# Wavelet attention and int8 feed-forward block on 8 cores: constant matrix in 7 operations, filler matmuls, first blocks in halves, weight slabs held back

### Which function is being tuned?

```python
qkv = query @ W_qkv.T + b_qkv                    # only q and v are used
cq = _haar_wavedec(q, M)                         # M = 3 levels along the sequence
cv = _haar_wavedec(v, M)
for j in range(M):
    prod.append(cq[j] * wq * (cv[j] * wv))
prod.append(cq[M] * cv[M])
a = prod[0]
for d in prod[1:]:
    a = _haar_idwt_step(a, d)
out = a.transpose(0, 2, 1, 3).reshape(B, L, D) @ W_out.T + b_out
x = _layernorm(x + out)
x = _layernorm(x + ffn(x))                       # (silu(x Wg') * (x Wu')) Wd', weights int8 / 127
```

### What does the change do?

The Haar matrix is built in 7 operations: GpSimd clears 64 columns and sets two diagonals in them; VectorE makes the other columns out of these with 5 small operations (the square of the columns takes their sign away, sums and differences of the halves give the coarser levels). TensorE gets filler matmuls (128x512, on a tile of ones, into bank 3, results unused): 12 ahead of the first `haar_mm`, 5 or 6 at four later places. Blocks 0, 2 and 3 are computed in halves of 256 tokens, so that each half waits for two of its four tiles, and halves are put between the `haar_mm` of tiles 1 to 7. Slab 1 is issued right after the diagonals and slabs 2 to 7 once x tile 4 has landed. The transforms of tiles 8 to 15 stand two blocks later than before, on all three engines. ScalarE runs one small Copy ahead of its first eviction.

```diff
--- before.py
+++ after.py
@@ -120,6 +120,7 @@
     qb = at16("t_q", o_t + 4096, 4 * TG)
     pr = at16("t_p", o_t + 8192, 2 * 1024)
     haar = at16("t_haar", o_t + 12288, 128)
+    ones = at16("t_ones", o_h + 65536, TG)
     assert o_t + 12288 + 256 <= AB
     h3 = h.rearrange("p (c t) -> p c t", t=1024)
     wd3 = wd.rearrange("p (c d) -> p c d", d=D)
@@ -168,7 +169,10 @@
 
     S = nc.alloc_semaphore
     s_memset = S("memset")
+    s_ones = S("ones_tile")
+    s_hdiag = S("haar_diagonals")
     s_haar = S("haar_matrix")
+    s_warm = S("act_table_warm")
     s_alpha = S("alpha")
     s_wfeat = S("wfeat_load")
     s_bias = S("bias_load")
@@ -270,17 +274,9 @@
             e.wait_ge(s_yst[i], 16 * n_st)
 
     def pool_prog(e):
-        e.memset(cons[:, 0:1], EPS).then_inc(s_memset, 1)
-        e.memset(cons[:, 2:3], -0.5).then_inc(s_half, 1)
-
         def slab_load(c):
             e.dma_start(out=slabt(c, 0), in_=wq_d[c]).then_inc(s_slab[2 * c], 16)
             e.dma_start(out=slabt(c, 1), in_=wv_d[c]).then_inc(s_slab[2 * c + 1], 16)
-
-        def haar_diag(n, cols, pattern, off, sign):
-            e.wait_ge(s_haar, n)
-            e.affine_select(out=cols, in_=cols, pattern=pattern, compare_op=ALU.not_equal, fill=sign,
-                            base=-off, channel_multiplier=1).then_inc(s_haar, 1)
 
         def wo_load(kk):
             e.dma_start(out=wo[:, D * kk:D * (kk + 1)], in_=wo_d[kk]).then_inc(s_wo[kk], 16)
@@ -320,17 +316,16 @@
                             op=ALU.add).then_inc(s_dr, 1)
 
         slab_load(0)
-        e.memset(haar, 0.0).then_inc(s_haar, 1)
+        e.memset(cons[:, 0:1], EPS).then_inc(s_memset, 1)
+        e.memset(cons[:, 2:3], -0.5).then_inc(s_half, 1)
+        e.memset(haar[:, 64:128], 0.0).then_inc(s_hdiag, 1)
         for k in range(2):
-            haar_diag(1 + k, haar[:, 64:128], [[-1, 64]], 64 * k, 1.0 - 2.0 * k)
-        for k in range(4):
-            haar_diag(3 + k, haar[:, 32:64], [[-1, 32]], 32 * k, 1.0 - 2.0 * (k % 2))
-        for k in range(4):
-            haar_diag(7 + k, haar[:, 0:32].rearrange("p (s g) -> p s g", g=16), [[0, 2], [-1, 16]], 32 * k, 1.0)
-        for k in range(4):
-            haar_diag(11 + 2 * k, haar[:, 0:16], [[-1, 16]], 32 * k + 16, 1.0)
-            haar_diag(12 + 2 * k, haar[:, 16:32], [[-1, 16]], 32 * k + 16, -1.0)
-        for c in range(1, NCH):
+            e.wait_ge(s_hdiag, 1 + k)
+            e.affine_select(out=haar[:, 64:128], in_=haar[:, 64:128], pattern=[[-1, 64]], compare_op=ALU.not_equal,
+                            fill=1.0 - 2.0 * k, base=-64 * k, channel_multiplier=1).then_inc(s_hdiag, 1)
+        slab_load(1)
+        e.wait_ge(s_x[4], 16)
+        for c in range(2, NCH):
             slab_load(c)
         for kk in range(NCH):
             wo_load(kk)
@@ -371,6 +366,10 @@
             down_residual(pair, 1)
 
     def tensor_prog(e):
+        def keep_busy(n):
+            for _ in range(n):
+                e.matmul(pb[3], ones[:, 0:128], ones, start=True, stop=True, skip_group_check=True)
+
         def haar_mm(t):
             e.wait_ge(s_cast, t + 1)
             for i in range(2):
@@ -383,20 +382,40 @@
                                   start=True, stop=True, skip_group_check=True)
                 mm.then_inc(s_hm, 1)
 
-        def proj(b):
+        def proj_part(b, si):
             c, u = BLOCKS[b]
             e.wait_ge(s_hev, 8 * (u + 1))
-            for si in range(2):
-                e.wait_ge(s_slab[2 * c + si], 16)
-                if b >= 2:
-                    if si == 0:
-                        e.wait_ge(s_q, 4 * (b - 1))
-                    else:
-                        e.wait_ge(s_pv, 2 * (b - 1))
-                for kk in range(8):
-                    mm = e.matmul(pb[2 * (b % 2) + si], slabt(c, si)[:, 128 * kk:128 * (kk + 1)],
-                                  xh[:, u // 2, kk, TG * (u % 2):TG * (u % 2 + 1)],
-                                  start=(kk == 0), stop=(kk == 7))
+            e.wait_ge(s_slab[2 * c + si], 16)
+            if b >= 2:
+                if si == 0:
+                    e.wait_ge(s_q, 4 * (b - 1))
+                else:
+                    e.wait_ge(s_pv, 2 * (b - 1))
+            for kk in range(8):
+                mm = e.matmul(pb[2 * (b % 2) + si], slabt(c, si)[:, 128 * kk:128 * (kk + 1)],
+                              xh[:, u // 2, kk, TG * (u % 2):TG * (u % 2 + 1)],
+                              start=(kk == 0), stop=(kk == 7))
+            mm.then_inc(s_proj, 1)
+
+        def proj(b):
+            proj_part(b, 0)
+            proj_part(b, 1)
+
+        def proj_half(b, i, si):
+            c, u = BLOCKS[b]
+            cols = slice(256 * i, 256 * (i + 1))
+            e.wait_ge(s_hev, 8 * u + 4 * (i + 1))
+            e.wait_ge(s_slab[2 * c + si], 16)
+            if b >= 2 and i == 0:
+                if si == 0:
+                    e.wait_ge(s_q, 4 * (b - 1))
+                else:
+                    e.wait_ge(s_pv, 2 * (b - 1))
+            for kk in range(8):
+                mm = e.matmul(pb[2 * (b % 2) + si][:, cols], slabt(c, si)[:, 128 * kk:128 * (kk + 1)],
+                              xh[:, 0, kk, TG * u + 256 * i:TG * u + 256 * (i + 1)],
+                              start=(kk == 0), stop=(kk == 7), skip_group_check=True)
+            if i == 1:
                 mm.then_inc(s_proj, 1)
 
         def wout_mm(t, n, ks):
@@ -431,20 +450,40 @@
                 for n in range(2):
                     wout_mm(t, n, (7,)).then_inc(s_wout, 1)
 
-        e.wait_ge(s_haar, 19)
-        for t in range(4):
-            haar_mm(t)
-        proj(0)
+        e.wait_ge(s_ones, 1)
+        keep_busy(12)
+        e.wait_ge(s_haar, 5)
+        haar_mm(0)
+        keep_busy(5)
+        haar_mm(1)
+        keep_busy(6)
+        proj_half(0, 0, 0)
+        haar_mm(2)
+        keep_busy(5)
+        proj_half(0, 0, 1)
+        haar_mm(3)
+        keep_busy(5)
+        proj_half(0, 1, 0)
+        proj_half(0, 1, 1)
         haar_mm(4)
+        proj_part(1, 0)
         haar_mm(5)
-        proj(1)
+        proj_part(1, 1)
         haar_mm(6)
+        proj_half(2, 0, 0)
+        proj_half(2, 0, 1)
         haar_mm(7)
-        for b in range(2, 16):
+        proj_half(3, 0, 0)
+        proj_half(3, 0, 1)
+        proj_half(2, 1, 0)
+        proj_half(2, 1, 1)
+        proj_half(3, 1, 0)
+        proj_half(3, 1, 1)
+        for b in range(4, 16):
             proj(b)
-            if b in (5, 7, 9, 11):
-                haar_mm(b + 3)
-                haar_mm(b + 4)
+            if b in (7, 9, 11, 13):
+                haar_mm(b + 1)
+                haar_mm(b + 2)
         for c in range(NCH):
             proj(16 + 2 * c)
             proj(17 + 2 * c)
@@ -609,6 +648,8 @@
             e.activation(out=rs[:, L % 2:L % 2 + 1], in_=rs[:, L % 2:L % 2 + 1], func=AF.Exp,
                          bias=0.0, scale=-0.5).then_inc(s_rs, 1)
 
+        e.wait_ge(s_memset, 1)
+        e.activation(out=cons[:, 1:2], in_=cons[:, 0:1], func=AF.Copy, bias=0.0, scale=1.0).then_inc(s_warm, 1)
         for t in range(4):
             haar_evict(t)
         e.wait_ge(s_alpha, 5)
@@ -620,9 +661,9 @@
         haar_evict(7)
         for b in range(2, 16):
             q_evict(b)
-            if b in (5, 7, 9, 11):
-                haar_evict(b + 3)
-                haar_evict(b + 4)
+            if b in (7, 9, 11, 13):
+                haar_evict(b + 1)
+                haar_evict(b + 2)
         e.wait_ge(s_memset, 1)
         for c in range(NCH):
             q_evict(16 + 2 * c)
@@ -960,6 +1001,22 @@
                 e.tensor_tensor(out=xrt(t)[:, TG * n:TG * (n + 1)], in0=pb[_wout_bank(t, n)],
                                 in1=xrt(t)[:, TG * n:TG * (n + 1)], op=ALU.add).then_inc(s_y1, 1)
 
+        def haar_matrix():
+            sq = a1[:, 0:2, :]
+            e.wait_ge(s_hdiag, 3)
+            e.tensor_tensor(out=sq[:, 0], in0=haar[:, 64:128], in1=haar[:, 64:128], op=ALU.mult).then_inc(s_haar, 1)
+            e.wait_ge(s_haar, 1)
+            e.tensor_tensor(out=haar[:, 32:64], in0=sq[:, 0, 0:32], in1=sq[:, 0, 32:64],
+                            op=ALU.subtract).then_inc(s_haar, 1)
+            e.wait_ge(s_haar, 2)
+            e.tensor_tensor(out=sq[:, 1, 0:32], in0=haar[:, 32:64], in1=haar[:, 32:64], op=ALU.mult).then_inc(s_haar, 1)
+            e.wait_ge(s_haar, 3)
+            e.tensor_tensor(out=haar[:, 0:16], in0=sq[:, 1, 0:16], in1=sq[:, 1, 16:32], op=ALU.add).then_inc(s_haar, 1)
+            e.tensor_tensor(out=haar[:, 16:32], in0=sq[:, 1, 0:16], in1=sq[:, 1, 16:32],
+                            op=ALU.subtract).then_inc(s_haar, 1)
+
+        e.memset(ones, 1.0).then_inc(s_ones, 1)
+        haar_matrix()
         for t in range(4):
             cast(t)
         alphas()
@@ -975,8 +1032,8 @@
         inverse(1, 0)
         for c in range(2, NCH):
             for i in range(2):
-                if c < 6:
-                    cast(2 * c + 4 + i)
+                if 3 <= c < 7:
```

(1 more changed line is left out.)

### What did one profiled run look like?

The page is one execution under the profiler, slowest core; times in us unless marked ns, Lnnn a source line. Parts: engine busy times, 40 slices in busy tenths (PEclk is TensorE's granted clock), DMA queues, the critical chain, the costliest instruction groups (busy, mean ns, idle before and its releaser), DMA issues.

```text
span 643.0 us, 10104 instructions; the slowest of 8 cores (641.0 to 643.0 us)
## 1 busy us (share of the span) xinstructions
PE 615.9 (96%) x2912; PEld 280.1 (44%) x2912; DVE 486.0 (76%) x768; ACT 248.7 (39%) x539; POOL 89.6 (14%) x147
## 2 busy tenths in 40 slices
PE   1899999999999999999999999999999999999995
PEld 1445444444444444444444444444444444444442
DVE  1255455667897798988989997888787787799954
ACT  2445423222114545455463112245555555611211
POOL 6910000400001111011100011220100100020111
PEclk9999999999999999999999999999999999999998
DMA  8999996396201952212307021432231231001211
GB/s 204 215 242 217 158 155 88 95 166 135 34 1 56 342 192 105 92 67 77 121 2 118 14 107 59 163 100 99 85 112 66 81 117 66 2 0 47 86 65 67
DMA packets 35238, 67.80 MB, mean 105 GB/s; under 512 B 19184, under 2 KB 19184, under 8 KB 34672
## 3 DMA queue, kind: packets, MB, share of 16 engines
q0 software_dynamic: 13248, 46.14, 28.7%
q1 hardware_dynamic: 21936, 21.01, 12.0%
HBM read 45.12 MB, written 8.39 MB: 83 GB/s over the span
## 4 chain that ended last, share of the span: by engine, by line
PE 89%; DVE 4%; issue 3%; ACT 1%; POOL 1%; DMA 1%; DVEq 0%; POOLq 0%; ACTq 0%
PE pb L472 43%; PE pb L479 18%; PE pb L397 18%; PE pb L404 9%; DVE t_tf L854 1%; PE pb L382 1%; ACT t_xh L585 1%; POOL t_haar L282 1%; DMA t_w<-wgu 1%; DVE t_yb L899 1%; DVE t_bst L794 1%; DVE t_w L825 0%; DVE pb L940 0%; DVE t_hs L874 0%; DVE t_yb L808 0%
## 5 line engine op out<-in xcount | busy, mean ns | idle before, releaser
L472 PE MATMUL pb<-t_x1T,t_w 128*128 128x512 bf16 x768 | 174.6, 379 | 1.6 <-ACT t_sg L675 1.1
L397 PE MATMUL pb<-t_xh,t_slab 128*128 128x512 bf16 x512 | 115.5, 385 | 2.9 <-ACT t_xh L585 2.9
L472 PEld LDWEIGHTS pb<-t_x1T,t_w 128*128 128x128 bf16 x768 | 74.7, 98 | 93.5 <-issue 4.5
L479 PE MATMUL pb<-t_wd,t_h 128*128 128x512 bf16 x384 | 85.5, 379 | 0.0
L397 PEld LDWEIGHTS pb<-t_xh,t_slab 128*128 128x128 bf16 x512 | 50.4, 99 | 64.0 <-issue 6.8
L675 ACT ACTIVATE t_sg<-pb 128x512 f32<-128x512 f32 x96 | 57.1, 595 | 30.0 <-DVE pb L940 30.0
L479 PE MATMUL pb<-t_tf,t_hs 128*128 128x512 bf16 x288 | 65.7, 379 | 1.8 <-DVE t_tf L854 1.3
L472 PE MATMUL pb<-t_tx,t_w 128*128 128x512 bf16 x288 | 66.1, 379 | 0.4 <-issue 0.2
L472 PE MATMUL pb<-t_x1n,t_w 128*128 128x512 bf16 x288 | 66.1, 379 | 0.1
L479 PEld LDWEIGHTS pb<-t_wd,t_h 128*128 128x128 bf16 x384 | 37.6, 98 | 45.3
L404 PE MATMUL pb<-t_wo,t_mix 128*128 128x512 bf16 x256 | 56.6, 379 | 0.0
(11 more groups left out here) (74 smaller groups left out, 698.7 us busy)
## 6 DMA issues: line engine op xcount, KB each, us to landing
t_w<-wgu POOLq DMA_DIRECT2D x24, 768.0 KB, 4.1
t_xr<-xn SPq DMA_DIRECT2D x16, 512.0 KB, 13.5
t_xr<-bout POOLq DMA_DIRECT2D x16, 512.0 KB, 54.6
y<-t_yb SPq DMA_DIRECT2D x15, 512.0 KB, 2.6
t_w<-wgu POOLq DMA_DIRECT2D x24, 256.0 KB, 3.1
t_wd<-wd POOLq DMA_DIRECT2D x4, 1536.0 KB, 9.9
t_slab<-wq POOLq DMA_DIRECT2D x8, 256.0 KB, 17.4
t_slab<-wv POOLq DMA_DIRECT2D x8, 256.0 KB, 19.2
```

What stands on the lines that cost most here:

```text
L397: mm = e.matmul(pb[2 * (b % 2) + si], slabt(c, si)[:, 128 * kk:128 * (kk + 1)], xh[:, u // 2, kk, TG * (u % 2):TG * (u % 2 + 1)], start=(k ...
L472: mm = e.matmul(pb[bank], w[:, 128 * kk:128 * (kk + 1)], x[:, kk, :], start=(opens and kk == 0), stop=(kk == 3), skip_group_check=True)
L479: mm = e.matmul(pb[bank], left[:, c], right[:, c], start=(opens and c == 0), stop=(c == NK - 1), skip_group_check=True)
```

### How fast was the old version?

| | |
|---|---|
| time before, median of 3 | 646.7 us (645.96 to 648.15) |
| the profiled execution's own time | 644.71 us |
| its span | 643.0 us (slowest core, core 1; the cores 641.0 to 643.0) |
| TensorE (PE) busy | 615.9 us, 96% |
| VectorE (DVE), ScalarE (ACT), GpSimd (POOL) busy | 486.0, 248.7, 89.6 us |
| chain that ended last | PE 89%, DVE 4%, issue 3% |
| PE L397, projections, 128x512, 512 of them | 115.5 us busy |
| first slices of PE in 40 (16 us each) | 1, 8, then 9 |
| granted TensorE clock, mean of the cores | 0.996 to 0.999 |

### What did the forecast say?

The prediction took TensorE's input to bound the first 45 us, then TensorE itself. Blocks 0 to 3 ending at 33 instead of 38.5 us gain 5.5 us, less 0.4 us for waits: 641.6 us, range 639.8 to 644.4.

### Faster or slower?

About level: a run takes 0.42% less time than it did.

| | before | after |
|---|---|---|
| time, median | 646.1 us (644.44 to 648.15, 8 executions) | 642.75 us (641.0 to 645.32, 8 executions) |
| ratio after / before | | 0.9958, 95% interval 0.9941 to 0.9974 |
| profiled execution: time, span | 644.71, 643.0 us (core 1) | 642.15, 640.5 us (core 6) |
| spans of the eight cores | 641.0 to 643.0, median of the dies 642.0 and 641.8 | 636.9 to 640.5, median of the dies 637.6 and 638.2 |
| PE busy | 615.9 us | 619.1 us (the fillers among it) |

The change makes the kernel 0.42% faster, by the ratio 2.7 us (0.0042 x 646.1), by the medians 3.35 us. The span of the median core, in the mean over executions, went from 642.0 (the later set) to 638.1 us, a gain of 3.9 us; the slowest core gains less, and the metric is the slowest core.

What follows compares the result with a forecast made beforehand.

Steps and rivals of the forecast that it cites:

- TensorE is short of input in the first 45 us: Start of the kernel: TensorE lacks input, not speed; its first matmul waits until 11.5 us for the constant matrix.
- what is saved there stays saved: After the first blocks: TensorE paces the rest, so little gives the gain back; 0.4 us subtracted for waits.
- the end of blocks 0 to 3: First four projection blocks: through at about 33 us instead of about 38.5, a gain of 5.5 us.
- x tile 7 sets the start: First blocks after the change: the start is set by x tile 7, cast between 26 and 28 us.
- about a wash: Early loads: slab 1 ahead of tiles 2 and 3, slabs 2 to 7 behind tile 4, roughly cancel for tile 7.
- the fast rate before block 0 counts: Start of TensorE: fillers bring its fast rate before block 0; before, 16 projections took 6.32 us, the next 3.62.
- The way to the other side: Block 4 onward: slabs 2 to 7, six microseconds later, stall it; 3 us lost twice gives 647.5 us; slower 0.03.

### Why the direction was right and the gain half of the forecast

**The measured outcome and its main cause.** The kernel became 0.42% faster (ratio 0.9958, interval 0.9941 to 0.9974; medians 646.1 and 642.75 us). The cause is the new order of TensorE's first blocks, halves of 256 tokens and parts of blocks put between the transforms. Put alone into the kernel before, with the slow matrix, slabs (the projection weights) not held back and no fillers, it gives 0.9938 (0.9917 to 0.9959). That run also has ScalarE's small Copy and the later transforms of tiles 8 to 15. With all the rest of the change, these two among it, and the old order of the first blocks the time is that of before, 1.0000 (0.9982 to 1.0018); some 1.7 us of that run went into a late weight load at 414 us, which has no shown link to the order. The profile shows how: TensorE has work while tiles 5 to 7 come in, and only one and a half blocks instead of two whole ones, with a 1.85 us wait for an eviction ahead of them, stand behind the transform of tile 7. On core 1, from the first transform to block 4, the waits of TensorE fall from 4.5 us in four to 2.1 us in two by the order alone, and the same work takes 21.1 instead of 22.4 us, as less of it runs at the slow rate. Block 4 (the fifth projection block; behind it TensorE's work is the same in all these kernels) starts 2.5 us earlier by the order alone (35.6 against 38.1 us on the median core) and 3.4 us earlier by it among the rest of the change (33.7 against 37.1).

**Right: TensorE is short of input in the first 45 us, and what is saved there stays saved.** On core 1 block 4 started 4.7 us earlier and the span fell by 4.8 us; on core 6, 0.9 us (37.5 to 36.6) and 0.6 (641.1 to 640.5). The forecast had 5.1 us, from core 1's rows. It holds only roughly: with the old order put back block 4 still started 1.0 us earlier, and the kernel gained nothing.

**The term that was mis-sized: the end of blocks 0 to 3, and one core's gain taken for the time's.** The forecast let blocks 0 to 3 end at about 33 us, without a difference between cores. On the median core they ended at 33.7, but on the slowest at 36.6 us, and the time is the slowest core's. The slowest core is 3.2 us behind the median one after the change, in the mean of 8 executions, and 1.5 us before (16 executions of a later set). So of the 3.9 us that the median core's span gains, the slowest core's span keeps 2.2; the ratio says 2.7 us, with an interval of 1.7 to 3.8 us.

**A sum that does not come out.** The forecast added to tile 7's cast 0.7 us for the cast, 0.5 us for the transform and 48 half matmuls of 0.12 us. From a cast at 27.0 us, its middle value, that is 34.0 us, not 33; 33 needs a cast at 26.0. With 34.0 its gain would have been 4.1 us instead of 5.1 and its time 642.6 us, beside a measured 642.75. That nearness would have been luck, as the terms differ: on core 1 the cast began at 26.12 us, TensorE came to the transform 1.2 us after the cast had ended, and the 48 half matmuls took 5.24 us, not 5.76.

**Wrong: x tile 7 sets the start.** On seven of the eight cores it did not set it before the change either; only core 4 waited for its cast, 0.90 us. Core 1 before, the transforms of tiles 6 and 7 on TensorE and their evictions on ScalarE:

```profile
28.64 1.06 PE L382 MATMUL pb<-t_haar,t_xbf 128*128 128x128 bf16 x16
29.13 2.07 ACT L585 ACTIVATE t_xh<-pb 128x512 bf16<-128x512 f32 x4 [0.81 <-PE pb L382]
```

Tile 7's cast was over at 27.71 us (27.02 + 0.69), and TensorE, busy with block 1, began the transforms of tiles 6 and 7 at 28.64. The 1.85 us that the forecast called a wait for tile 7 were a wait for the evictions of these two transforms, done at 31.20 us. The new order puts half blocks over them. After the change tile 7 came as forecast or earlier (cast at 24.9 to 26.4 us, forecast 26 to 28) and was not waited for. The unbroken run began with tile 4, cast at 19.9 to 21.8 us where it had been 16.5 to 18.6. The forecast had called the moved slabs "about a wash" (slab 1, the weights of the second chunk, issued ahead of tiles 2 and 3, and the others behind tile 4). They are, for tile 7. For tile 4 they are not: with slab 1 issued only behind tile 2, tile 4 was back at 16.8 to 18.3 us on seven of the eight cores. That gained nothing, as block 1 then waited up to 3.2 us for slab 1, and the granted clock fell on six cores: block 4 at 35.9 us, ratio 0.9985. The first five tiles and the first two slabs are needed together, and their order only chooses which one is awaited. On a core where tile 4 came at 21.8 us TensorE idled 2.57 us and then ran part of its work at the lower clock (granted mean 0.73 from 20 to 25 us); from tile 4 to block 4 it needed 1.4 us more than core 1. That the late core is due to this in every execution is not shown; only the profiled one shows it. With the two small loads moved away from in front of tile 4 the latest core started block 4 at 35.1 instead of 36.6 us in one profile, and the ratio was 0.9936, with an interval that overlaps that of the change.

**Wrong: the fast rate before block 0 counts.** Without any filler the ratio is 0.9936 (0.9920 to 0.9953) and block 4 starts at 33.8 us. Eight early half matmuls then take 1.86 us instead of 1.03, but in time that TensorE spends waiting for the next tile anyway, and real work has brought the fast rate before tile 4 arrives (sixteen half matmuls in 1.91 us at 18.4 us). Nor do the fillers keep the rate: with them the granted clock fell on three of eight cores before block 4, without them on two, and in the kernel before and with the order alone on none.

**The matrix and the hold.** The 7-operation matrix is ready at 5.1 us instead of 11.2, and that lets GpSimd issue slabs 7 us earlier, which would harm: without the hold tile 7 comes at 32 to 33 us, block 4 starts at 39.5 us and the kernel is slower than before, 1.0056 (1.0043 to 1.0070). The slow matrix had in effect been a hold. Matrix, hold and fillers together move block 4 forward by 1.9 us on top of the order (35.6 to 33.7 us on the median core), and the time by nothing that the intervals show (0.9938 and 0.9958 overlap). The slowest core is 3.2 us behind the median one with them and 1.2 us with the order alone. Which part does that is open: without the fillers it is 1.6 us and with the small loads moved 1.5 us, in four executions each of another set.

**The way to the other side, slabs late for block 4 and its successors,** did not come, though slab 2 was issued 7.7 us later than before on core 1 (20.63 against 12.91 us; the forecast had six): block 4 and its successors ran without a gap (64 matmuls in 13.98 us, before 13.97), and on no core did TensorE wait 0.2 us or more between block 4 and 180 us.

### What carries over to other kernels?

When the first tiles arrive one by one, give the main engine an order in which each tile frees work of its own, before making the preparation ahead of them shorter: the order alone was the whole gain here, and the fast matrix and the fillers added none that could be measured. Before an engine is freed early, ask what it issues next and which transfer that slows. Read the gain of a change on all cores, since the time is that of the core whose transfers came last.

### What did the runs show of the hardware that I had not expected?

- Slow matmuls and the granted clock need not agree at the start: before the change 16 projections take 6.32 us on core 1, loads of weights 0.43 us apart (512 columns in 0.427 us are 1.2 GHz) from 18.1 to 23.6 us, while the granted clock of that stretch reads 1.00. The spacing of the matmuls tells the level, the column alone does not.
- With slabs 2 to 7 not held back, a second filled queue cost the first one 1.4 us per 512 KB tile (3.35 against 1.95 us apart), with the DMA share near 1.0 in both cases.
- Where TensorE idles for a tile early on, the granted clock may fall or not: after 2.47 and 2.57 us it fell on cores 7 and 6 of the changed kernel, after 1.66 us on core 0, and after 2.35 us on core 3 it stayed at 1.00.
